# Adding gathered rows up on TensorE in steps of two chunks

## The chip, the cores and the metric

The kernel runs on one core of a Trainium2 chip, as one program without loops. Its time is the device time of one execution in microseconds; the number that counts is the median of several runs. The profile is that of one further execution.

## The reference

Two layers run over x of 4 batches, 1024 tokens and 128 channels. The first is a linear attention with a local-window attention and feed-forward behind it. The second, which the change touches, is a gathering attention: each token predicts a frequency and a phase, reads 33 pairs of neighbouring rows of its own batch, weights them by head and sums them up. A mixture of 8 experts follows. Cut to the part that matters (h = 8 heads of 16 channels, S = 33):

```
wave = silu(x @ wave_w.T + wave_b);  w = silu(x @ kernel_w.T + kernel_b)   # per token and head
pos  = clip(base + s_idx * freq_avg + phase_avg, 0, L - 1)
lo   = floor(pos);  hi = min(lo + 1, L - 1);  frac = pos - lo
g    = xh[b, lo] + frac * (xh[b, hi] - xh[b, lo])          # 33 rows per token
out  = einsum('blshd,blhs->blhd', g, w)                     # sum over the 33 samples
return silu(out @ out_w.T)
```

## The kernel before

Each batch has a first part (the first layer) and a second part (the gathering attention). The second part of a batch runs beside the first part of the next one; the last batch's runs beside the expert steps. Every engine goes through one list of steps in one order: `schedule` lays it out from hand-written times, and behind a time `TAIL_AT` the list is that of `tail_steps`, where `merge` deals the expert steps (`beside`) out evenly between the steps of the last second part. The last 12 steps of that part (`CLEAR`) and the rest of the expert steps follow unmixed.

The second part of a batch handles 8 tiles of 128 tokens; a tile has 11 chunks (`NCH`) of 3 samples (`SC`), so a batch has 88 chunks in two halves of 44 (`BCH`). A chunk n goes through three engines:

- GpSimd, `gather` (L711): three indirect DMAs, each of which fetches for 128 tokens the pair of rows of one sample from a table in DRAM into buffer n % 5 of `gat` (`GB` = 5). Ahead of them it waits through `chunk_added` until TensorE has added chunk n - 5 up. The step `("g", n)` on GpSimd issues the gather of chunk n + 4; the first four are issued with the positions. Once a tile, step `w` multiplies up the weights there.
- VectorE, step `("g", n)` (L1216): waits for the three DMAs and multiplies the 128x768 values of the buffer by their weights in place, then raises `c_prod`.
- TensorE, step `("acc", n)` (L1567): waits for `c_prod`, then six products of 128x128 with the identity, which turn the six blocks of the chunk and add them up in the PSUM bank `c0`; the last one raises `c_acc` (or, at the end of a half, marks the bank full).

In the list, the addition of a chunk stands `LAG` = 2 chunks behind its product, and its time is moved by `SUM_LAG`. After 44 chunks ScalarE copies the bank (`cT`), and TensorE multiplies it by the output weights (`co`). A table `SECOND_KEYS` says with which step a PSUM bank is taken; the bank of a half's sum is taken with the half's first addition.

The feed-forward of the first part stands at L1515 and L1524 on TensorE and L1154 on VectorE; the projections at L1467, ScalarE's copies of them at L828 and the norm on VectorE at L1120. The expert products stand at L1639 to L1644.

Of the kernel before, what the change touches and what calls it, by code (L numbers as in the profile page):

```python
# [14 lines left out]
P = 128  # L15
B, N, D = 4, 1024, 128
# [27 lines left out]
SC = 3  # L44
NCH = S // SC
CHUNKS = T * NCH
BCH = TB * NCH
GB = 5
LAG = 2
# [13 lines left out]
def plan(steps):  # L63

    where, nxt, turns = {}, {}, {}
    for part_, b, what, *a in steps:
        for key, pool in KEYS[part_][what](*a):
            i = nxt.get(pool, 0)
            bank = pool[i % len(pool)]
            nxt[pool] = i + 1  # L70
            where[(b, *key)] = (bank, turns.get(bank, 0))
            turns[bank] = turns.get(bank, 0) + 1
    return where, turns
# [67 lines left out]
def second_times():  # L141

    lag = {"acc": SUM_LAG, "cT": SUM_LAG + 0.05, "co": SUM_LAG + 0.1}
    steps, late, out = second_steps(), second_head(1), []
    for i, step in enumerate(steps[:HEAD]):
        out.append((NEXT_AT + (NEXT_GATHER - NEXT_AT) * i / HEAD, step))
    for i, step in enumerate(late):
        out.append((HEAD_AT + (GATHER_AT - HEAD_AT) * i / len(late), step))
    for what, *a in steps[HEAD:]:
        if (what, *a) not in late:  # L150
            n = when(what, *a)
            if n < AHEAD_CHUNKS:
                time = NEXT_GATHER + (NEXT_END - NEXT_GATHER) * n / AHEAD_CHUNKS
            else:
                time = GATHER_AT + (GATHER_END - GATHER_AT) * (n - AHEAD_CHUNKS) / (CHUNKS - AHEAD_CHUNKS)
            out.append((time + lag.get(what, 0), (what, *a)))
    return out


def schedule(e):  # L160

    out = []
    for b in range(B):
        out += [(PERIOD * b + time, ("first", b, *step)) for time, step in first_times(e)]
        out += [(PERIOD * b + time, ("second", b, *step)) for time, step in second_times() if b < B - 1 or time < TAIL_AT]
    return [step for _, step in sorted(out, key=lambda x: x[0])] + tail_steps()
# [9 lines left out]
def second_head(j):  # L176
    return [("x2t", j)] + [("wk", t) for t in range(TB * j, TB * (j + 1))] + [("pos", j)]


def second_steps():  # L180

    steps = second_head(0) + [("w", 0)]
    for n in range(CHUNKS + LAG):
        if n < CHUNKS:
            steps.append(("g", n))
            if n % NCH == NCH // 2 and n // NCH + 1 < T:
                steps.append(("w", n // NCH + 1))
        if n >= LAG:
            steps.append(("acc", n - LAG))
            if (n - LAG + 1) % BCH == 0:  # L190
                j = (n - LAG) // BCH
                steps += [("cT", j), ("co", j)]
        if n == HALF_TABLE - GB:
            steps += second_head(1)
    return steps
# [43 lines left out]
def tail_steps():  # L239
# [44 lines left out]
    "x2t": lambda j: [(("x2t", j), ("c1",) if j else PROJ)],  # L284
    "wk": lambda t: [(("wk", t), ("c1",) if t >= TB else PROJ)],
    "pos": lambda j: [], "w": lambda t: [], "g": lambda n: [], "cT": lambda j: [],
    "acc": lambda n: [(("sum", n // BCH), ("c0",))] if n % BCH == 0 else [],
    "co": lambda j: [(("co", j), ("c1",))],
}
MOE_BANKS = ("pa", "pb", "ta", "tb")  # L290
# [13 lines left out]
def build(nc, A):  # L304
    where, turns = plan(schedule("pe"))

    with ExitStack() as ctx:
        def sb(name, shape, dt=F32):
            return ctx.enter_context(nc.sbuf_tensor(name, shape, dt))


        psum = {n: ctx.enter_context(nc.psum_tensor(n, [P, BLK], F32)) for n in ("pa", "pb", "ta", "tb", "c0", "c1")}
# [17 lines left out]
        ident = sb("ident", [P, P])  # L330
# [41 lines left out]
        def part(which, *shape):  # L372
            n = 1
            for s in shape:
                n *= s
            at = used[which]
            used[which] = at + n
            v = (pool_c if which == "c" else pool_a)[:, at:at + n]
            if len(shape) == 1:
                return v  # L380
            names = " ".join(f"d{i}" for i in range(len(shape)))
            return v.rearrange(f"p ({names}) -> p {names}", **{f"d{i}": s for i, s in enumerate(shape)})
# [44 lines left out]
        gat = part("c", GB, SC, 2 * D)  # L427
# [66 lines left out]
        SEM = {n: ctx.enter_context(nc.semaphore(n)) for n in PER}  # L494
# [8 lines left out]
        def reach(eng, sem, value):  # L503

            if not isinstance(value, int) or value > 0:
                eng.wait_ge(sem, value)
                if not isinstance(value, int) and eng in (nc.gpsimd, nc.sync):
                    apart(eng)

        def apart(eng):  # L510

            eng.nop(nofuse=True)
# [5 lines left out]
        def wait_norm(eng, name, m, b):  # L518
            sem, n = norm(name, m)
            wait(eng, sem, b, n + 1)  # L520

        def wait(eng, name, b, n):

            reach(eng, SEM[name], b * PER[name] + n)
# [9 lines left out]
        def wait_drained(eng, key, b):  # L534

            if b >= 0:
                bank, n = where[(b, *key)]
                reach(eng, drained[bank], n + 1)

        def wait_free(eng, key, b):  # L540

            bank, n = where[(b, *key)]
            reach(eng, drained[bank], n)
            return psum[bank]

        def full(key, b):
            return filled[where[(b, *key)][0]]
# [789 lines left out]
        def _(pe):  # L1337
# [5 lines left out]
            mm = PE.matmul  # L1343

            def turn_tiles(out, src, n=TB):

                for i in range(n):
                    ins = PE.transpose(out[:, P * i:P * (i + 1)], src(i), ident[:])  # L1348
                return ins
# [180 lines left out]
            def scores(b, l, t):  # L1530
# [12 lines left out]
                                     keys, start=False, stop=(pr == PAIRS - 1), skip_group_check=True)  # L1543
                ins.then_inc(full(("S", l, t), b), 1)

            def second(b, what, *a):
                if what == "x2t":
                    j, = a
                    wait_norm(pe, "out", 6 + j, b)
                    out = wait_free(pe, ("x2t", j), b)  # L1550
                    turn_tiles(out, lambda i: x2[:, BLK * j + P * i:BLK * j + P * (i + 1)]).then_inc(full(("x2t", j), b), 1)
                elif what == "wk":
                    t, = a
                    out = wait_free(pe, ("wk", t), b)
                    mm(out[:, 0:CW], x2[:, P * t:P * (t + 1)], wc[:], start=True, stop=True).then_inc(full(("wk", t), b), 1)
                elif what == "acc":

                    n, = a
                    j, i = divmod(n, BCH)
                    if i == 0:  # L1560
                        wait_free(pe, ("sum", j), b)
                    out = psum[where[(b, "sum", j)][0]]
                    wait(pe, "c_prod", b, n + 1)
                    c = P * (i // NCH)
                    parts = [gat[:, n % GB, s, D * h:D * (h + 1)] for s in range(SC) for h in range(2)]
                    for k, x in enumerate(parts):
                        ins = mm(out[:, c:c + P], x, ident[:], start=(i == 0 and k == 0),  # L1567
                                 stop=(i == BCH - 1 and k == len(parts) - 1), is_transpose=True, skip_group_check=True)
                    ins.then_inc(SEM["c_acc"] if i < BCH - 1 else full(("sum", j), b), 1)
                elif what == "co":  # L1570
                    j, = a
                    wait_drained(pe, ("sum", j), b)
                    apart(pe)
                    out = wait_free(pe, ("co", j), b)
                    for i in range(TB):
                        ins = mm(out[:, P * i:P * (i + 1)], cT[:, P * i:P * (i + 1)], ow2[:], start=True, stop=True)
                    ins.then_inc(full(("co", j), b), 1)
# [36 lines left out]
            def expert(what, q):  # L1614
# [30 lines left out]
                ins.then_inc(moe_full(what, q), 1)  # L1645

            run(pe, first, second, moe)

            def final_tiles(g):
# [148 lines left out]
```

## Time and profile before

| | us |
|---|---|
| median of 3 runs | 2492.55 |
| lowest, highest | 2480.15, 2493.41 |
| the profiled execution | 2495.68 |
| its span | 2493.9 |
| TensorE busy | 1745.1 |
| VectorE busy | 1298.1 |
| GpSimd busy | 1150.7 |
| ScalarE busy | 973.6 |

The span begins with the first instruction and ends with the last; the rest of the execution's time lies around it. Busy time counts an engine's own work, not the issue of instructions or its waits. A row of the trace gives the start and the length of an instruction (or of several alike, x3), and in brackets how long its engine had idled before and what ended that: an operation, a DMA, the issue of the instruction, or "remote", which is a releaser that the profile does not name.

### The profile page before, as it was taken

How to read it: one execution, taken by the hardware profiler on the slowest of the kernel's cores; microseconds unless marked ns; L12 is line 12 of the kernel's file. 1: busy time of each engine (PE TensorE's matmuls, PEld its weight loads, DVE VectorE, ACT ScalarE, POOL GpSimd, SP SyncE). 2: the span in 40 equal slices, each digit the busy share in tenths (PEclk: the TensorE clock that was granted, in tenths of full speed). 3: DMA queues.
4: the chain of work that ended last, by engine and by line, in shares of the span. 5: the costliest groups of instructions: out<-in, count | busy, mean ns of one | idle time of the engine just before them, and what ended most of it. 6: DMA issues, size and time to landing. Idle time of an engine off the chain costs nothing.

```text
span 2493.9 us, 31061 instructions
## 1 busy us (share of the span) xinstructions
PE 1745.1 (70%) x11745; PEld 1124.4 (45%) x11753; DVE 1298.1 (52%) x2182; ACT 973.6 (39%) x2344; POOL 1150.7 (46%) x1136
## 2 busy tenths in 40 slices
PE   5676675646777766656767756567677657898867
PEld 3243342434444534434445434344445335666547
DVE  6655634556666635556567435555566343333333
ACT  3455553213444533134444631144345323343332
POOL 0000006476665335766556074765553355676620
PEclk8888987878899878878899888688888778998975
DMA  3000013233232222233223131332222242232311
GB/s 117 13 18 13 14 30 81 62 95 94 83 87 85 56 60 69 90 97 88 77 81 94 30 94 57 97 91 82 80 82 59 48 142 69 88 92 88 89 32 34
DMA packets 92374, 178.16 MB, mean 71 GB/s; under 512 B 21434, under 2 KB 49220, under 8 KB 91972
## 3 DMA queue, kind: packets, MB, share of 16 engines
q0 software_dynamic: 50688, 138.48, 19.9%
q1 hardware_dynamic: 41540, 37.70, 5.4%
q8 instruction: 95, 1.56, 0.3%
q14 instruction: 51, 0.42, 0.1%
HBM read 150.93 MB, written 8.92 MB: 64 GB/s over the span
## 4 chain that ended last, share of the span: by engine, by line
PE 35%; DVE 22%; ACT 13%; issue 11%; POOL 9%; another core or an unknown queue 8%; DMA 2%; SPq 0%; POOLq 0%; DVEq 0%; ACTq 0%
POOL pool_c L711 8%; PE c L1567 4%; ACT prob L852 4%; DVE pool_c L1216 3%; PE pb L1467 3%; PE pa L1467 2%; DVE ssq L1120 2%; DVE pool_a L1173 2%; PE tb L1348 2%; DVE nmax L1130 2%; PE sc L1632 2%; DMA pool_c<-rows_of_x,idx 2%; PE ta L1497 1%; ACT pool_a L763 1%
## 5 line engine op out<-in xcount | busy, mean ns | idle before, releaser
L711 POOL DMA_INDIRECT pool_c<-rows_of_x,idx x1056 | 1091.3, 1033 | 1236.2 <-DVE idx L1282 586.7
L1567 PE MATMUL c<-ident,pool_c 128*128 128x128 f32 x2112 | 344.9, 306 | 163.6 <-DVE pool_c L1216 113.1
L1567 PEld LDWEIGHTS c<-ident,pool_c 128*128 128x128 f32 x2112 | 283.2, 159 | 289.4 <-issue 191.3
L1216 DVE TENSOR_TENSOR pool_c<-pool_c 128x768 f32<-128x768 f32 x352 | 332.8, 957 | 151.9 <-DMA pool_c<-rows_of_x,idx 113.1
L852 ACT ACTIVATE prob<-sc,nmax 128x128 f32<-128x128 f32 x512 | 179.7, 377 | 233.5 <-DVE nmax L1130 190.5
L763 ACT COPY pool_a<-tb 128x512 f32<-128x512 f32 x188 | 111.3, 592 | 106.0 <-PE tb L1348 75.0
L1467 PE MATMUL pa<-wqkv,pool_a 128*128 128x512 f32 x192 | 124.1, 734 | 24.0 <-issue 7.7
L1467 PE MATMUL pb<-wqkv,pool_a 128*128 128x512 f32 x192 | 127.0, 750 | 15.5 <-ACT vring L763 5.9
L1120 DVE TENSOR_REDUCE ssq<-pool_a 128x16 f32<-128x1024 f32 x64 | 78.0, 1218 | 107.6 <-ACT pool_a L828 82.3
L1130 DVE TENSOR_REDUCE nmax<-sc 128x8 f32<-128x1024 f32 x64 | 78.1, 1221 | 97.9 <-remote 88.4
L1348 PE MATMUL tb<-ident,pool_a 128*128 128x128 f32 x544 | 106.6, 330 | 30.4 <-ACT pool_a L763 24.6
L1348 PEld LDWEIGHTS tb<-ident,pool_a 128*128 128x128 f32 x544 | 82.4, 175 | 91.4 <-issue 82.4
L1348 PE MATMUL ta<-ident,pool_a 128*128 128x128 f32 x288 | 59.4, 343 | 83.9 <-DVE pool_a L1143 62.2
L1497 PE MATMUL ta<-vring,pool_a 128*64 128x64 f32 x1024 | 94.4, 240 | 26.2 <-issue 25.9
L852 ACT ACTIVATION_READ_ACCUMULATOR prob<-sc,nmax 128x1 f32 x512 | 110.9, 217 | 0.0
L1497 PE MATMUL ta<-vmix,pool_a 128*64 128x64 f32 x1024 | 92.9, 239 | 15.9 <-issue 13.1
L1497 PEld LDWEIGHTS ta<-vmix,pool_a 128*64 128x64 f32 x1024 | 75.7, 148 | 34.8 <-issue 34.3
L1497 PEld LDWEIGHTS ta<-vring,pool_a 128*64 128x64 f32 x1024 | 76.3, 149 | 30.4 <-issue 30.4
L1515 PE MATMUL pb<-pool_a,w 128*128 128x512 f32 (+1 forms) x96 | 65.9, 776 | 33.2 <-ACT lnq L872 17.1
L1515 PE MATMUL pa<-pool_a,w 128*128 128x512 f32 (+1 forms) x96 | 65.2, 769 | 32.1 <-ACT lnq L872 18.6
L1348 PEld LDWEIGHTS ta<-ident,pool_a 128*128 128x128 f32 x288 | 41.7, 174 | 100.1 <-DVE pool_a L1143 71.9
L828 ACT ACTIVATE pool_a<-pb 128x512 f32<-128x512 f32 x64 | 38.3, 599 | 117.0 <-PE pb L1467 65.9
(414 smaller groups left out, 3355.8 us busy)
## 6 DMA issues: line engine op xcount, KB each, us to landing
pool_c<-rows_of_x,idx POOLq DMA_INDIRECT x1056
vmix<-vring SPq DMA_DIRECT2D x128, 128.0 KB
rows_of_x<-x2tok SPq DMA_DIRECT2D x16, 256.0 KB
xtok<-in_x SPq DMA_DIRECT2D x4, 512.0 KB, 5.2
x_of_all<-x2tok SPq DMA_DIRECT2D x8, 256.0 KB, 2.3
out<-pool_c SPq DMA_DIRECT2D x8, 256.0 KB, 2.6
wqkv<-in_wqkv SPq DMA_DIRECT2D x1, 1536.0 KB
xtok<-x_of_all SPq DMA_DIRECT2D x3, 512.0 KB
```

Of the source, the lines that this page charges most:

```text
L711: pool.indirect_dma_start(gat[:, n % GB, s, :], None, table, bass.IndirectOffsetOnAxis(ap=idx[:, t, SC * c + s:SC * c + s + 1], axis=0),). ...
L763: nc.scalar.copy(dst, src[:, :] if view is None else view(src)).then_inc(empty(key, b), 1)
L852: ins = nc.scalar.activation(prob[:, n % 2, pr, e, :], sc[:, e, P * pr:P * (pr + 1)], ACT.Exp, bias=nmax[:, n % 2, e, pr:pr + 1], accum_ou ...
L1120: V.tensor_reduce(ssq[:, t % 2, 0, :], sq[:, :, :].rearrange("p w (h d) -> p (w h) d", h=HB), AXX, ALU.add).then_inc(SEM["b_ss"], 1)
L1130: V.tensor_reduce(nmax[:, n % 2], sc[:, :, :].rearrange("p e (r k) -> p e r k", r=PAIRS), AXX, ALU.max, negate=True).then_inc(SEM["b_max"], 1)
L1173: V.tensor_tensor(qn[:, w], src[:, :].rearrange("p (h d) -> p h d", h=HB), ap3(ssq[:, t % 2, 1, HB * w:HB * (w + 1)], [[1, HB], [0, DH]]), ...
L1216: V.tensor_tensor(g4, g4, wv, ALU.mult).then_inc(SEM["c_prod"], 1)
L1348: ins = PE.transpose(out[:, P * i:P * (i + 1)], src(i), ident[:])
L1467: mm(out[:, :], hT[:, P * n:P * (n + 1)], wqkv[:, l, c:c + INNER], start=True, stop=True).then_inc(full(key, b), 1)
L1497: ins = mm(out[q, DH * (2 * pr + e):DH * (2 * pr + e + 1)], PT[:, n % 2, pr, e, q], v[:, 2 * pr + e, :], start=True, stop=True, skip_group ...
L1515: mm(out[0:w, :], w1[:, l, c:c + w], hn[:, :], start=True, stop=True).then_inc(full(key, b), 1)
L1567: ins = mm(out[:, c:c + P], x, ident[:], start=(i == 0 and k == 0), stop=(i == BCH - 1 and k == len(parts) - 1), is_transpose=True, skip_g ...
```

## The change

`second_steps` puts an addition into the list only for every odd chunk, at the place where that chunk's addition stood before. The step then adds the even chunk before it and the odd one, six products each, one behind the other. Each chunk still waits for its own product and raises its own count, now in a function `add_chunk` whose body is that of the former step. The bank of a half's sum is taken with chunk 1 of the half, since no step for chunk 0 is left. Gathers, products, buffers and all other steps keep their order; in `tail_steps` the list that `merge` mixes is shorter by the steps left out.

```diff
@@ -186,7 +186,8 @@
             if n % NCH == NCH // 2 and n // NCH + 1 < T:
                 steps.append(("w", n // NCH + 1))
         if n >= LAG:
-            steps.append(("acc", n - LAG))
+            if (n - LAG) % 2:
+                steps.append(("acc", n - LAG))
             if (n - LAG + 1) % BCH == 0:
                 j = (n - LAG) // BCH
                 steps += [("cT", j), ("co", j)]
@@ -284,7 +285,7 @@
     "x2t": lambda j: [(("x2t", j), ("c1",) if j else PROJ)],
     "wk": lambda t: [(("wk", t), ("c1",) if t >= TB else PROJ)],
     "pos": lambda j: [], "w": lambda t: [], "g": lambda n: [], "cT": lambda j: [],
-    "acc": lambda n: [(("sum", n // BCH), ("c0",))] if n % BCH == 0 else [],
+    "acc": lambda n: [(("sum", n // BCH), ("c0",))] if n % BCH == 1 else [],
     "co": lambda j: [(("co", j), ("c1",))],
 }
 MOE_BANKS = ("pa", "pb", "ta", "tb")
@@ -1543,6 +1544,20 @@
                                      keys, start=False, stop=(pr == PAIRS - 1), skip_group_check=True)
                 ins.then_inc(full(("S", l, t), b), 1)
 
+            def add_chunk(b, n):
+
+                j, i = divmod(n, BCH)
+                if i == 0:
+                    wait_free(pe, ("sum", j), b)
+                out = psum[where[(b, "sum", j)][0]]
+                wait(pe, "c_prod", b, n + 1)
+                c = P * (i // NCH)
+                parts = [gat[:, n % GB, s, D * h:D * (h + 1)] for s in range(SC) for h in range(2)]
+                for k, x in enumerate(parts):
+                    ins = mm(out[:, c:c + P], x, ident[:], start=(i == 0 and k == 0),
+                             stop=(i == BCH - 1 and k == len(parts) - 1), is_transpose=True, skip_group_check=True)
+                ins.then_inc(SEM["c_acc"] if i < BCH - 1 else full(("sum", j), b), 1)
+
             def second(b, what, *a):
                 if what == "x2t":
                     j, = a
@@ -1555,18 +1570,8 @@
                     mm(out[:, 0:CW], x2[:, P * t:P * (t + 1)], wc[:], start=True, stop=True).then_inc(full(("wk", t), b), 1)
                 elif what == "acc":
 
-                    n, = a
-                    j, i = divmod(n, BCH)
-                    if i == 0:
-                        wait_free(pe, ("sum", j), b)
-                    out = psum[where[(b, "sum", j)][0]]
-                    wait(pe, "c_prod", b, n + 1)
-                    c = P * (i // NCH)
-                    parts = [gat[:, n % GB, s, D * h:D * (h + 1)] for s in range(SC) for h in range(2)]
-                    for k, x in enumerate(parts):
-                        ins = mm(out[:, c:c + P], x, ident[:], start=(i == 0 and k == 0),
-                                 stop=(i == BCH - 1 and k == len(parts) - 1), is_transpose=True, skip_group_check=True)
-                    ins.then_inc(SEM["c_acc"] if i < BCH - 1 else full(("sum", j), b), 1)
+                    for n in (a[0] - 1, a[0]):
+                        add_chunk(b, n)
                 elif what == "co":
                     j, = a
                     wait_drained(pe, ("sum", j), b)
```

## Rows read from the trace of the kernel before

**Rows 1.** The page: busy time of one engine, and the chain's shares by engine.

```profile
PE 1745.1 (70%) x11745; PEld 1124.4 (45%) x11753; DVE 1298.1 (52%) x2182; ACT 973.6 (39%) x2344; POOL 1150.7 (46%) x1136
...
PE 35%; DVE 22%; ACT 13%; issue 11%; POOL 9%; another core or an unknown queue 8%; DMA 2%; SPq 0%; POOLq 0%; DVEq 0%; ACTq 0%
```

**Rows 2.** The page's costliest group: busy us, mean ns | idle before.

```profile
L711 POOL DMA_INDIRECT pool_c<-rows_of_x,idx x1056 | 1091.3, 1033 | 1236.2 <-DVE idx L1282 586.7
```

**Rows 3.** Waits of the whole span: us in total, times, longest us.

```profile
POOL pool_c L711 <- PE c L1567: 275.5, 84, 15.1
...
PE c L1567 <- DVE pool_c L1216: 113.1, 29, 12.6
```

**Rows 4.** Timeline of TensorE, 386 to 421: start us, us, what.

```profile
400.99 1.54 PE L1567 MATMUL c<-ident,pool_c 128*128 128x128 f32 x6 [11.61 <-DVE pool_c L1216]
...
412.05 1.47 PE L1567 MATMUL c<-ident,pool_c 128*128 128x128 f32 x12
413.36 0.60 PE L1348 MATMUL pb<-ident,xtok 128*128 128x128 f32 x4
```

**Rows 5.** Timeline of TensorE in the tail, from 2335.

```profile
2340.93 0.82 PE L1567 MATMUL c<-ident,pool_c 128*128 128x128 f32 x6
2341.59 1.02 PE L1639 MATMUL pa<-pool_a,rot 128*128 128x512 f32 x2
```

**Rows 6.** Timeline of VectorE, 398 to 421.

```profile
405.98 0.75 DVE L1154 SCALAR_TENSOR_TENSOR up<-pb,cols,lnq 128x512 f32<-128x512 f32 x1 [3.31 <-PE pb L1515]
...
420.07 0.96 DVE L1216 TENSOR_TENSOR pool_c<-pool_c 128x768 f32<-128x768 f32 x1 [3.94 <-DMA pool_c<-rows_of_x,idx]
```

**Rows 7.** Timeline of GpSimd at the opening's gathers, 455 to 480.

```profile
458.18 0.94 POOL L711 DMA_INDIRECT pool_c<-rows_of_x,idx  x1 [12.97 <-PE c L1567]
...
468.64 0.94 POOL L711 DMA_INDIRECT pool_c<-rows_of_x,idx  x1 [7.02 <-PE c L1567]
...
474.49 0.94 POOL L711 DMA_INDIRECT pool_c<-rows_of_x,idx  x1 [2.11 <-PE c L1567]
475.73 1.60 POOL L711 DMA_INDIRECT pool_c<-rows_of_x,idx  x1 [0.30 <-issue]
```

**Rows 8.** Timeline of three engines at the exit, 526 to 545.

```profile
527.12 1.91 PE L1467 MATMUL pb<-wqkv,pool_a 128*128 128x512 f32 x2
...
532.08 0.96 DVE L1216 TENSOR_TENSOR pool_c<-pool_c 128x768 f32<-128x768 f32 x1 [1.76 <-DMA pool_c<-rows_of_x,idx]
...
538.12 0.60 ACT L828 ACTIVATE pool_a<-pb 128x512 f32<-128x512 f32 x1 [18.09 <-remote]
...
542.20 1.22 DVE L1120 TENSOR_REDUCE ssq<-pool_a 128x16 f32<-128x1024 f32 x1 [9.16 <-issue]
```

**Rows 9.** Timeline of GpSimd and VectorE in the middle, 655 to 690.

```profile
659.36 0.98 POOL L711 DMA_INDIRECT pool_c<-rows_of_x,idx  x1 [3.89 <-PE c L1567]
...
683.58 0.95 DVE L1216 TENSOR_TENSOR pool_c<-pool_c 128x768 f32<-128x768 f32 x1
```

**Rows 10.** Windows: stretch, us, busy of PE PEld DVE ACT POOL, clock, DMA, GB/s.

```profile
383.00:909.00 526.00, 358.28 (x2564) 228.16 (x2566) 297.37 (x490) 205.44 (x522) 293.43 (x281) 0.84 0.28 79
...
2077.00:2394.00 317.00, 270.12 (x1509) 198.61 (x1508) 105.79 (x142) 112.12 (x177) 212.87 (x219) 0.90 0.30 87
```

**Rows 11.** Waits in the tail, 2077 to 2394: us in total, times, longest.

```profile
DVE pool_c L1216 <- DMA pool_c<-rows_of_x,idx: 43.5, 22, 5.1
...
POOL pool_c L711 <- remote: 30.4, 15, 3.1
...
POOL pool_c L711 <- PE c L1567: 22.7, 11, 11.3
```

**Rows 12.** Timeline of TensorE: an early addition of the tail, the last ones.

```profile
2093.75 0.82 PE L1567 MATMUL c<-ident,pool_c 128*128 128x128 f32 x6
...
2381.79 5.43 PE L1567 MATMUL c<-ident,pool_c 128*128 128x128 f32 x30
2392.28 1.54 PE L1567 MATMUL c<-ident,pool_c 128*128 128x128 f32 x6 [5.05 <-DVE pool_c L1216]
```

## The prediction

> **What bounds the kernel now.** I read the shares of the page and its chain first. No engine is full: GpSimd (POOL) works 1150.7 of the 2493.9 us span, and the chain that ended last passes from engine to engine, 35% TensorE, 22% VectorE, 8% waits whose releaser the profile does not name [rows 1]. So the time is set by hand-overs, and next come the page's costliest group, the gathers, and the two steps behind each: 1056 indirect gathers of 1033 ns on POOL, three to a chunk [rows 2], one product of 0.95 us on VectorE [rows 9] and six turning products on TensorE. The waits by line show the loop that these three form [rows 3]: POOL stood 275.5 us for additions of TensorE (84 times), and TensorE 113.1 us for products (29 times). The ring has five buffers (GB), and a gather of chunk n + 5 waits for the addition of chunk n. Two stretches decide what a later addition costs: the opening of a batch's second part, where POOL waits for TensorE, and the tail after the last first part, where POOL alone is busy 212.87 of 317 us, and with 0.3 us of issue in front of most gathers hardly rests [rows 7, 10].
>
> **Fewer switches on TensorE.** The change removes no matmul: 176 pairs of twelve replace 352 groups of six, and TensorE's own records price the packing. Six take 0.82 us busy, twelve 1.47, so a pair would save 2 x 0.82 - 1.47 = 0.17 us, or 176 x 0.17 = 30 us of busy time in all, of which the chain's TensorE share would bring 0.35 x 30 = 10 us to the end [rows 1, 4, 5]. But from start to start six take 2341.59 - 2340.93 = 0.66 us and twelve 413.36 - 412.05 = 1.31: twice 0.66 is 1.32, and the next instruction would go no sooner [rows 4, 5]. The starts are what the next work sees; I take -5, between 0 and -10. (At the lower clock six take 1.54 us busy [rows 4]; nothing in the change touches that.)
>
> Starts that come 0.66 us apart leave no gap for packing to win. The Trainium skill, page "TensorE: Matmul & The Clock Gate", section "Step-by-step: what each phase is for", says that TensorE's queue pulls weight loads ahead of matmuls under way, so a group's loads already lie behind the work before it; that speaks against this change. By that rule the packing is worth nothing, and the forecast would be 5 us later, 2514; the starts agree with it, the busy times do not.
>
> **Waits that TensorE no longer has.** The wait for the even chunk's product moves back to just before the odd one's; steps of the other part between them go earlier. At a batch's opening TensorE stands 11.61 us for product 0 [rows 4], and behind it stands a feed-forward step for which VectorE then waits 3.31 us [rows 6]. Now that step goes ahead of the pair. But the products that follow run dry on gathers anyway (3.94 us for a DMA [rows 6]), so the gain is swallowed there: 0, bound -3.3 x 4 = -13. Elsewhere a freed even wait brings the odd one forward to the same product time; no gain is taken.
>
> **Buffers come free later: the opening.** Each even chunk's addition is now issued with the odd one behind it, so gather n + 5 of an even n starts later; the odd one's place is as before. No other step of any engine's list moves here; POOL's gathers stand in the same order with the same waits. In the opening POOL waits 12.97, 7.02 and 2.11 us for the additions that release chunks 14, 15 and 16 (at 458.18, 468.64 and 474.49), then runs almost without a pause [rows 7]. By the list, additions 10 and 11 become one step, so chunks 15 and 16 are both released at the place of 11, near 474.5, and the run behind them is late by one chunk, 3 gathers x (0.95 + 0.30) = 3.75 us, say 4. The run's end sets products such as the one at 532.08, but what is next there, the norm on VectorE at 542.20, waited 9.16 us and for ScalarE, which itself starts at 538.12 on a signal without a name [rows 8]. So those 4 us mostly lie under 9 us of cover: 2 for each of three batches, +6, between 0 and 3 x 4 = 12.
>
> **Buffers come free later: the middle.** Between a batch's opening and its end POOL is far ahead: the gather at 659.36 is of the chunk (54) that VectorE takes up only at 683.58 [rows 9]. An addition later by a chunk's time, 4 us, is hidden by these 20 us: 0. If that cover goes, each such place costs what the gathers of one chunk take, 4 us; I carry no bound of its own for it beyond the rival on signals below.
>
> **Buffers come free later: the tail.** Here the 239 expert steps are dealt out evenly between the steps of the last second part, and that list becomes shorter by its even additions. By the two lists, seven expert steps lay between the issue of an addition and that of the product on the buffer it released (addition 74, product 79); now it is four. The additions at 2093.75 and 2340.93 are 19 and 74, with 180 expert steps between them: 247.2 / 180 = 1.37 us each [rows 5, 12]. So seven steps gave 9.6 us, four give 5.5. The need is 0.3 + 3.45 of gathers (three of 0.95 with two issues of 0.30), and 1.8 to land (the lone product at 532.08 started 1.76 us after idling on its DMA; I use that idle as an estimate of the landing): 5.5 [rows 7, 8]. The margin falls from 4 us to none. Steps vary, so about half of the pairs will be short and VectorE will stand at the product, with the expert steps of its list queued behind it, and TensorE and ScalarE behind those. That wait is there already, 43.5 us in 22 pieces; what can grow is what POOL now rests between gathers, 30.4 + 22.7 = 53 us [rows 11]. I take a quarter, +13, between 0 (POOL keeps up, its rests only move) and +53 (all of it comes on top).
>
> **The end.** The expert steps run out before the last five or six chunks. Before, TensorE was at chunk 82 with its expert work behind it near 2382 and the last addition ended at 2392.28 + 1.54 = 2393.8 [rows 12]. With pairs, gathers of 85, 86 and 87 stand behind the last expert step where two did: three chunks x 3.75 = 11.25, + 1.8 + 0.95 + 1.5 = 15.5 us against the 11.8 between those two times: +3, between 0 and +4.
>
> **Sum**, against the profiled execution of 2495.7 us: -5 + 0 + 6 + 0 + 13 + 3 = +17, so 2512.7. That execution lies 3 us above the median of the runs, 2492.55; from the median the forecast is 2509. The bounds: all gains and no costs -10 - 13 = -23 (rival B has a larger one), no gains and all costs 12 + 53 + 4 = +69; they will not all fall on one side.
>
> **The rivals.**
> *A, forecast, 2509* (its own range 2497 to 2525): the ring is in effect one buffer shorter and the tail feels it. For it: the tail's rests and the arithmetic of four steps. Against: only a part of the tail's chain is the gathers.
>
> *B, faster, 2472*: half of TensorE's waits for products go. Of its 113.1 us [rows 3] half belong to even chunks, 56; at the 35% that TensorE has in the chain 0.35 x 56 = 20 us come through to the end. With the full 10 us of packing and the opening and the end at their sizes, but the tail at none, that is -20 - 10 + 6 + 3 = -21. It decides if the first part's steps, set free ahead of a pair, are what the batch waits for. For it: TensorE has the largest share of the chain. Against: the waits sit where gathers are late, and the pair waits for the later one.
>
> *C, no change, 2492*: rests and covers swallow both sides; every delay lies under POOL's rests and the 9 us of the exit. For it: no work is added or removed.
>
> *D, much slower, 2534*: waits without a named releaser grow. They are 8% of the chain, 200 us [rows 1]. While POOL gathers, what TensorE has done is seen late: the matmuls begun at 527.12 last 1.91 us, and ScalarE starts on them at 538.12, 9.1 us behind [rows 8]. Pairs release two chunks at once, so POOL would rest half as often and work twice as long; an eighth more of these 200 us is +25, on top of A's 2509 that makes 2534. Against: the same rests, merged, may let more signals through.
>
> That the change does not do what it says is not a case: the order is laid down when the program is built, and both chunks stand in one step.
>
> **How the numbers follow.** A 0.40, B 0.23, C 0.20, D 0.17. The likeliest is A: 2509 us. The range reaches from just below B's middle to above D's, 2470 to 2541, which leaves out the outer half of B (0.11) and about half of D (0.08). A measurement of this kernel can tell about 0.5%, 12.5 us, from no change: faster is under 2480, slower over 2505. B gives faster 0.23; C and the third of A below 2505 give the same, 0.20 + 0.13 = 0.33; the rest is slower, 0.27 + 0.17 = 0.44.
>
> **What would show it.** Packing: twelve matmuls of 1.47 us in each place, and whether the start behind a pair comes 1.31 us after it. Opening: the gathers of chunks 15 and 16 back to back near 474, and the norm of 542.20 later by 0 to 4. Tail: VectorE's wait for the gathers' DMA over 43.5 us, and the stretch longer than 317 us. Late signals: ScalarE's start at the exit more than 9 us behind its matmuls, and a share of unnamed releasers in the chain above 8%. I am wrong if the tail is not longer although its waits moved, or if the stretch of the first overlapped batch, 526 us from opening to opening [rows 10], moves by more than 5 us.

## The result, and the profile after

Ten runs of the changed kernel have a median of 2516.41 us, ten of the kernel before 2489.64: slower, by a ratio of 1.0123 with a 95% interval of 1.0095 to 1.015. The profiled execution took 2524.13 us against 2495.68. The forecast was 2509 from a base of 2492.55, so +0.7% where +1.2% came; the way was right and the time inside the range, but the places were not those of the sum. A sign that the prediction had named for being wrong came too: the stretch of the first overlapped batch moved by more than 5 us (by 7.2, below).

The page after, with the lines of [rows 1] and [rows 2]:

```profile
PE 1786.4 (71%) x11745; PEld 1145.5 (45%) x11753; DVE 1302.1 (52%) x2182; ACT 975.5 (39%) x2344; POOL 1141.7 (45%) x1136
...
PE 36%; DVE 18%; ACT 13%; POOL 13%; issue 13%; another core or an unknown queue 6%; DMA 2%; SPq 0%; POOLq 0%; DVEq 0%; ACTq 0%
...
L1217 DVE TENSOR_TENSOR pool_c<-pool_c 128x768 f32<-128x768 f32 x352 | 332.7, 953 | 258.6 <-DMA pool_c<-rows_of_x,idx 220.2
L1557 PE MATMUL c<-ident,pool_c 128*128 128x128 f32 x2112 | 325.7, 307 | 148.8 <-DVE pool_c L1217 114.3
```

As many matmuls as before keep TensorE busy 41.3 us longer (1745.1 before). GpSimd's share of the chain rose from 9 to 13%, that of unnamed releasers fell from 8 to 6.

Waits of the whole span after, answering to [rows 3] (us in total, times, longest):

```profile
POOL pool_c L712 <- PE c L1557: 351.0, 74, 13.7
...
DVE pool_c L1217 <- DMA pool_c<-rows_of_x,idx: 220.2, 95, 5.1
...
PE c L1557 <- DVE pool_c L1217: 114.3, 35, 11.3
...
POOL pool_c L712 <- remote: 49.9, 26, 3.0
```

GpSimd stands longer but less often for additions (275.5 us in 84 pieces before), and TensorE still stands as long for products (113.1 before): waits were merged, not saved.

Where the time went is read from windows that run from the first gather of each second part to that of the next, and for the last batch to its last product. First the kernel before, then the changed one (stretch, us, busy time of PE, PEld, DVE, ACT, POOL, granted clock as a share of full speed, DMA share, GB/s):

```profile
383.16:909.08 525.92, 358.28 (x2564) 228.16 (x2566) 297.37 (x490) 205.36 (x522) 293.43 (x281) 0.84 0.28 79
909.08:1435.12 526.04, 355.07 (x2564) 225.96 (x2566) 299.16 (x490) 205.54 (x523) 290.36 (x282) 0.84 0.28 79
1435.12:1970.45 535.33, 369.88 (x2564) 234.38 (x2566) 298.00 (x490) 204.49 (x521) 289.89 (x282) 0.82 0.28 76
1970.45:2392.22 421.77, 322.59 (x1710) 229.67 (x1710) 153.01 (x219) 140.97 (x218) 272.39 (x280) 0.85 0.33 93
```

```profile
384.32:917.41 533.09, 367.77 (x2564) 230.63 (x2566) 299.70 (x490) 205.64 (x522) 288.20 (x282) 0.82 0.28 78
917.41:1456.71 539.30, 374.59 (x2564) 238.40 (x2566) 299.67 (x490) 206.19 (x522) 288.64 (x281) 0.81 0.28 77
1456.71:1992.65 535.94, 370.56 (x2564) 234.45 (x2566) 299.57 (x490) 205.09 (x522) 288.26 (x281) 0.81 0.28 76
1992.65:2421.18 428.53, 331.31 (x1710) 233.42 (x1710) 152.45 (x219) 140.89 (x218) 271.98 (x280) 0.85 0.33 92
```

The three overlapped batches are 7.2, 13.3 and 0.6 us longer, 21 together, the last one 6.8. TensorE has the same matmuls in each and is busy 9.5, 19.5 and 0.7 us longer in the first three, at a lower granted clock. Time and clock go together here, also in the kernel before, whose third batch (0.82) is 9 us longer than its first two with the same work; which of the two leads, these rows do not say. One profile of each is little for such differences, so the runs below decide by their ratios.

In the opening the change did what its list says, only earlier. GpSimd after, answering to [rows 7]:

```profile
468.82 0.95 POOL L712 DMA_INDIRECT pool_c<-rows_of_x,idx  x1 [5.52 <-PE c L1557]
...
473.08 0.94 POOL L712 DMA_INDIRECT pool_c<-rows_of_x,idx  x1 [0.30 <-issue]
```

Chunks 15 and 16 are released together and gathered back to back, but at 468.8 and not near 474.5. And the exit, answering to [rows 8], comes earlier too:

```profile
520.40 2.05 PE L1468 MATMUL pb<-wqkv,pool_a 128*128 128x512 f32 x2 [0.26 <-issue]
...
523.13 0.60 ACT L829 ACTIVATE pool_a<-pb 128x512 f32<-128x512 f32 x1 [5.01 <-PE pb L1468]
...
533.54 1.21 DVE L1121 TENSOR_REDUCE ssq<-pool_a 128x16 f32<-128x1024 f32 x1
```

The projection is no longer queued behind the wait for chunk 26: it starts at 520.40 instead of 527.12, ScalarE follows 0.7 us after its end instead of 9.1, and the norm is 8.7 us earlier. All of that, and more, is given back further on in the batch. The same norm in the second and third batch, before and after:

```profile
1067.56 1.22 DVE L1120 TENSOR_REDUCE ssq<-pool_a 128x16 f32<-128x1024 f32 x1 [9.07 <-ACT pool_a L828]
...
1597.10 1.22 DVE L1120 TENSOR_REDUCE ssq<-pool_a 128x16 f32<-128x1024 f32 x1 [10.38 <-issue]
```

```profile
1066.76 1.21 DVE L1121 TENSOR_REDUCE ssq<-pool_a 128x16 f32<-128x1024 f32 x1
...
1605.08 1.21 DVE L1121 TENSOR_REDUCE ssq<-pool_a 128x16 f32<-128x1024 f32 x1
```

Counted from the batch's first gather, the norm comes after 149.2, 149.3 and 148.4 us, where it came after 159.0, 158.5 and 162.0. From there to the next first gather it takes 383.9, 390.0 and 387.6 us, where it took 366.9, 367.6 and 373.4. So the three batches gain 32.6 us up to the norm and lose 53.6 behind it. Part of the gain is chance: in the execution of the late release in the last batch alone (below), whose first three batches have the steps of the kernel before, the norm comes after 154.0, 157.8 and 152.6 us; against that one the gain is 17.4 us and the loss 48.5.

In the tail the row that was to grow did, from the 43.5 us in 22 pieces of [rows 11] (same stretch, 2100 to 2424):

```profile
DVE pool_c L1217 <- DMA pool_c<-rows_of_x,idx: 111.2, 45, 4.3
...
POOL pool_c L712 <- PE c L1557: 39.0, 14, 9.0
...
POOL pool_c L712 <- remote: 19.8, 9, 2.7
```

GpSimd's rests there, 53.1 us before, are 58.8 now: they were not used up, and the stretch grew only by 7.

### The profile page after: what moved, and what is told of

Its sections match the earlier page's. It is cut to its first block, busy times and chain, and to the rows that moved or that the text cites. A ratio compares the mean times of both kernels' runs of the same rounds, so it can differ in the third digit from the quotient of the medians.

```text
span 2522.3 us, 31061 instructions
## 1 busy us (share of the span) xinstructions
PE 1786.4 (71%) x11745; PEld 1145.5 (45%) x11753; DVE 1302.1 (52%) x2182; ACT 975.5 (39%) x2344; POOL 1141.7 (45%) x1136
## 4 chain that ended last, share of the span: by engine, by line
PE 36%; DVE 18%; ACT 13%; POOL 13%; issue 13%; another core or an unknown queue 6%; DMA 2%; SPq 0%; POOLq 0%; DVEq 0%; ACTq 0%
POOL pool_c L712 12%; PE c L1557 4%; ACT prob L853 4%; PE pa L1468 3%; PE pb L1468 3%; DVE pool_c L1217 2%; PE tb L1349 2%; DVE pool_a L1174 2%; DVE ssq L1121 2%; DVE nmax L1131 2%; PE sc L1637 2%; PE ta L1349 2%; DMA pool_c<-rows_of_x,idx 2%; ACT pool_a L764 2%
## 5 line engine op out<-in xcount | busy, mean ns | idle before, releaser
L1217 DVE TENSOR_TENSOR pool_c<-pool_c 128x768 f32<-128x768 f32 x352 | 332.7, 953 | 258.6 <-DMA pool_c<-rows_of_x,idx 220.2
L1557 PE MATMUL c<-ident,pool_c 128*128 128x128 f32 x2112 | 325.7, 307 | 148.8 <-DVE pool_c L1217 114.3
L764 ACT COPY pool_a<-tb 128x512 f32<-128x512 f32 x188 | 111.2, 592 | 100.0 <-PE tb L1349 72.3
L1543 PE MATMUL sc<-keyT,pool_a 64*64 64x128 f32 x2048 | 78.2, 280 | 10.1 <-issue 9.9
```

The costliest lines, as they stand in the source:

```text
L764: nc.scalar.copy(dst, src[:, :] if view is None else view(src)).then_inc(empty(key, b), 1)
L1217: V.tensor_tensor(g4, g4, wv, ALU.mult).then_inc(SEM["c_prod"], 1)
L1543: ins = mm(out[HALF * half:HALF * (half + 1), e, P * pr:P * (pr + 1)], qTs[rows, t % 2, pr, HALF * half:HALF * (half + 1)], keys, start=Fa ...
```

## The experiments

Each was timed in five rounds against the kernel before on the same chip; a ratio above 1 is slower. The theories: R, buffers that come free later cost the time; P, twelve products in one place stand in the way of first-part work; C, TensorE, with its additions bunched, is granted the slow clock for longer; S, buffers that come free two at a time cost by themselves, first thought of as long runs of gathers behind which TensorE's signals come late.

**Late release alone.** Single additions at their old places; only the gathers wait as with pairs:

```diff
         def chunk_added(eng, b, n):
+            n |= 1
```

> The kernel before, with single additions at their old places, in which a gather waits for the addition of the odd chunk of the pair whose buffer it takes (so buffers come free as late as with pairs). Theory R (buffers that come free later cost the time): about the time of pairs, 2510 to 2520 us, ratio 1.008 to 1.015. Theory C (TensorE, with its additions bunched, is granted the slow clock more often, 0.817 against 0.833): no change, ratio 0.998 to 1.003, granted clock 0.83. Theory P (twelve products in one place stand in front of first-part work that sets the end): no change, ratio 0.998 to 1.003.

1.010 (1.0073 to 1.0128). Without any bunching on TensorE most of the loss is there. The waits are those of pairs as well, with the product's wait for the DMA at 212.2 us:

```profile
POOL pool_c L712 <- PE c L1568: 313.6, 74, 12.3
...
DVE pool_c L1217 <- DMA pool_c<-rows_of_x,idx: 212.2, 94, 4.9
```

So P and C are not the whole of it. The granted clock has a median of 0.8285 over the executions, that of the kernel before on the same chip 0.830: this loss comes with the clock nearly where it was. The exit of the first batch:

```profile
522.33 1.92 PE L1468 MATMUL pb<-wqkv,pool_a 128*128 128x512 f32 x2
...
528.38 0.60 ACT L829 ACTIVATE pool_a<-pb 128x512 f32<-128x512 f32 x1 [13.07 <-remote]
...
529.50 1.22 DVE L1121 TENSOR_REDUCE ssq<-pool_a 128x16 f32<-128x1024 f32 x1 [1.23 <-ACT pool_a L829]
```

The projection still stands behind the addition of chunk 26 here, and yet the norms come as early as with pairs: 149.8, 150.5 and 149.2 us after the first gather. So the gain up to the norm does not need the wait that pairs no longer have. Behind the norm the three batches lose 32.1 us, against 53.6 with pairs. Whether the loss is lateness (R) was open, and six buffers and an earlier pair were to tell.

**The same in the last batch alone**, with `if b == B - 1:` ahead of that line:

> The kernel before, single additions, where only the gathers of the last batch's second part wait for the odd addition of each pair. If the loss of the late release is the tail's: 1.003 to 1.006 of the time before (8 to 15 us), and the overlapped batches as they were. If it is that of the overlapped batches: ratio 0.998 to 1.001.

1.0062 (1.0034 to 1.009): by the two ratios somewhat more than half of the late release's 1.0% arises in the last second part, though each has an error of 0.3. The profile of the late release agrees: its last batch takes 431.15 us, 9.4 more than before, and the three overlapped ones together 2.1 more.

**Pairs, and singles, with six buffers; pairs one chunk earlier.** The edits (those of six buffers are made to either kernel; the third makes room, and a form without it, with 10400 in place of 10144, did not fit and gave no time):

```diff
-GB = 5
+GB = 6
...
-        SIZE_A, SIZE_C = 11264, 9632
+        SIZE_A, SIZE_C = 11264, 10144
...
-        v8 = sb("v8", [E_, D])
+        v8 = cT[0:E_, 0:D]
```

```diff
-LAG = 2
+LAG = 1
```

> The changed kernel with six gather buffers in place of five, so that no buffer of a pair comes free later than a single one did with five. Theory R (buffers that come free later cost the time): the loss is gone, ratio 0.990 to 1.002. Theory P (twelve products in one place stand in front of first-part work that sets the end): the loss stays, ratio 1.008 to 1.013.

> The kernel before with six gather buffers, the control for pairs with six. R: ratio 0.985 to 1.0, faster or the same, and pairs with six are behind it by less than five-buffer pairs are behind the kernel before. P: ratio 0.998 to 1.002, and pairs with six stay 1.0% or more behind it.

> The changed kernel with each pair one chunk earlier in the lists (LAG 1 in place of 2): the even addition stands where it stood in the kernel before, the odd one a chunk earlier, so no buffer comes free later than before. R: the loss is gone, ratio 0.99 to 1.003, VectorE's wait for the gathers' DMA falls from 220 to 115 us or less. P: the loss stays, ratio 1.006 to 1.015.

Pairs with six: 1.0182 (1.0144 to 1.0219). Singles with six: 0.9984 (0.996 to 1.0009). Pairs a chunk earlier: 1.0146 (1.0105 to 1.0187). By the order of the lists no buffer is late in either form of pairs, and the loss stays: R, as I had put it, fell. (For pairs a chunk earlier R had also named a wait for the DMA of 115 us or less; it was 143.8, so that run is the weaker of the two.) Why pairs lose more with six buffers than with five, no run shows. In pairs with six the product's wait for the DMA is even shorter than before the change (113.1), and the time is longer all the same, so that wait is not what costs:

```profile
POOL pool_c L712 <- PE c L1557: 328.3, 72, 13.4
...
DVE pool_c L1217 <- DMA pool_c<-rows_of_x,idx: 79.9, 40, 4.4
...
POOL pool_c L712 <- remote: 51.6, 28, 3.6
```

**Two at a time, and not late.** Singles with six buffers and `n |= 1` in `chunk_added`:

> Single additions with six buffers, where a gather waits for the odd addition of the pair: a buffer comes free no later than in the kernel before (a spare one covers the delay), but two come free at once. Theory R (lateness): no loss, ratio 0.996 to 1.003. Theory S (buffers that come free two at a time make GpSimd gather in longer runs, behind which TensorE's signals come late): the loss is there, ratio 1.007 to 1.013. Theory P (bunched products on TensorE): no loss, 0.996 to 1.003.

1.0094 (1.0069 to 1.0119), against 0.9984 for singles with six: 1.1% for nothing but the release of buffers in twos, as S expects and R and P don't. Its three overlapped batches took 536.52, 532.54 and 535.17 us at granted clocks of 0.83, 0.84 and 0.83, those of singles with six 529.61, 524.92 and 525.95 at 0.84, 0.83 and 0.83: in these executions the loss is there without a lower clock. Its profile shows one thing that such runs of gathers do. TensorE, GpSimd and VectorE around a score step, first of this kernel, then of singles with six at the same step:

```profile
806.32 0.95 POOL L712 DMA_INDIRECT pool_c<-rows_of_x,idx  x1 [0.30 <-issue]
...
807.94 1.50 PE L1543 MATMUL sc<-keyT,pool_a 64*64 64x128 f32 x29
...
809.91 0.29 PE L1543 MATMUL sc<-keyT,pool_a 64*64 64x128 f32 x1 [0.48 <-issue]
...
811.29 0.38 PE L1543 MATMUL sc<-keyT,pool_a 64*64 64x128 f32 x2 [1.09 <-issue]
...
811.38 0.95 POOL L712 DMA_INDIRECT pool_c<-rows_of_x,idx  x1 [0.30 <-issue]
...
814.39 1.23 DVE L1131 TENSOR_REDUCE nmax<-sc 128x8 f32<-128x1024 f32 x1 [3.56 <-remote]
```

```profile
803.58 0.95 POOL L711 DMA_INDIRECT pool_c<-rows_of_x,idx  x1 [0.30 <-issue]
...
803.93 1.09 PE L1542 MATMUL sc<-keyT,pool_a 64*64 64x128 f32 x28
...
805.79 0.49 PE L1542 MATMUL sc<-keyT,pool_a 64*64 64x128 f32 x4 [0.77 <-issue]
...
806.06 0.95 POOL L711 DMA_INDIRECT pool_c<-rows_of_x,idx  x1 [1.53 <-remote]
...
808.25 1.22 DVE L1130 TENSOR_REDUCE nmax<-sc 128x8 f32<-128x1024 f32 x1 [1.42 <-remote]
```

Where the run of gathers goes on, the last three of 32 products come in drops, after gaps of 0.5 and 1.1 us, and VectorE starts 6.45 us after the first of them; where it ends at 804.5, there is one gap of 0.8 us, and VectorE starts 4.32 us after. That is one place. Over the three overlapped batches, TensorE's idle time that no releaser ends ("issue") is 146.9 us here and 110.7 in singles with six. A rest for GpSimd was to show whether it is the cause.

**Rests for GpSimd.** First a small memset ahead of each even chunk's gathers, then one large enough to be a rest, in the first three batches, in pairs and in singles:

```diff
+                if n % 2 == 0:
+                    nc.gpsimd.memset(scratch[:, b * CHUNKS + n:b * CHUNKS + n + 2], 0.0)
```

```diff
+                if n % 2 == 0 and b < B - 1:
+                    k = BCH * b + n // 2
+                    nc.gpsimd.memset(scratch[:], 0.0).then_inc(rested, 1)
+                    pool.wait_ge(rested, k + 1)
```

> The changed kernel with one small memset (128x2) on GpSimd in front of the gathers of each even chunk, which breaks up each run of two chunks. S: signals come through in the pause, ratio 1.002 to 1.009, below the 1.0123 of pairs. R and P: the pause only costs, ratio 1.012 to 1.016.

> The changed kernel with a real rest on GpSimd in front of the gathers of each even chunk of the first three batches: a memset of 128x432 into a spare tile whose completion GpSimd waits for (132 of them; the 128x2 one of the run before lay inside the 0.30 us of issue and left the gathers 1.25 us apart). Theory S (long runs of gathers hold up TensorE and its signals): the overlapped batches get back what they lost, ratio 1.002 to 1.008 against 1.0123 for pairs. Theories R and P: the rest only makes buffers later, ratio 1.012 to 1.02.

> The kernel before, single additions, with the same rest in the same places. S: its runs of gathers are broken up too, no loss or a gain, ratio 0.994 to 1.001. R: GpSimd's gathers come later by the rest, ratio 1.002 to 1.01. P: no change, 0.998 to 1.002.

The small one is no test. It lies in the issue time, and the gathers around it are 1.25 us apart as ever:

```profile
487.52 0.95 POOL L715 DMA_INDIRECT pool_c<-rows_of_x,idx  x1 [0.30 <-issue]
488.47 0.11 POOL L712 MEMSET scratch<- 128x2 f32 x1
488.77 0.95 POOL L715 DMA_INDIRECT pool_c<-rows_of_x,idx  x1 [0.19 <-issue]
```

So its 1.0089 (1.0054 to 1.0123) is pairs once more, as near as the intervals tell. With the large one (0.48 us each) pairs stand at 1.0129 (1.0094 to 1.0163) and singles at 1.0002 (0.9971 to 1.0033). With the rests no run of gathers is longer than six (8.5 us), where pairs have runs of up to 27 (37.1 us). TensorE's idle time that no releaser ends falls with that, from 137.8 us in the three overlapped batches of pairs to 82.5, but these batches last 1609.0 us against 1608.3. So a rest of half a microsecond thins out the drops and gives no time back, and in singles it costs nothing: S in its first form, through late signals, got no support. A gain could still hide behind VectorE's wait for the DMA, which rose from 220.2 to 258.5 us. Longer rests were not tried.

**Pacing by products.** Pairs with six, where a gather also waits for an earlier product:

```diff
+                if n >= GB - 1:
+                    wait(pool, "c_prod", b, n - 2)
```

> Pairs with six buffers, where the gather of chunk n also waits for the product of chunk n - 3, so that GpSimd is let go one chunk at a time again. S: the loss of pairs with six (1.018) is mostly gone, ratio 1.0 to 1.006, and GpSimd's runs of gathers are shorter. P: the loss stays, ratio 1.012 to 1.02.

1.0273 (1.0221 to 1.0325), worse than either theory. The wait that was to set the pace became GpSimd's main one within the ring, with 395.6 us; nothing on S or P follows from it.

**Extra work for TensorE, in pairs and in singles.** Six products of zeros, added to the same sum, at each place from which pairs took an addition (168 places, since the first chunk of a half has none; the tail's expert steps are then dealt out as in the kernel before), and the same in front of the even additions of singles:

```diff
+                elif what == "fill":
+                    j, i = divmod(a[0], BCH)
+                    if i:
+                        out = psum[where[(b, "sum", j)][0]]
+                        for k in range(2 * SC):
+                            mm(out[:, 0:P], zeros[:], ident[:], start=False, stop=False, is_transpose=True, skip_group_check=True)
```

> The changed kernel with six extra products of a tile of zeros, added to the same sum, at each place from which an even addition was taken (172 x 6 products that change nothing but TensorE's activity there, and the expert steps of the tail dealt out as before). C: the granted clock is back at 0.83 and the time falls from 2516 to 2490 to 2505 us, ratio 1.0 to 1.006. R: 2510 to 2525 us, ratio 1.008 to 1.014. P: more work stands in the way, 2520 to 2560 us, ratio 1.012 to 1.028.

> The kernel before, single additions, with the same six products of a tile of zeros in front of each even addition as in the run of pairs with the extra products (172 x 6, the control for it; that run stood at 1.0169 with a granted clock of 0.843). Theory C (pairs cost because TensorE is granted the slow clock for longer): with the clock held up by the extra work, single and pairs cost the same, ratio 1.012 to 1.020. Theory S' (buffers that come free two at a time cost by themselves, whatever the clock): the extra work costs 0.2 to 0.7% alone, ratio 1.002 to 1.007, and pairs stay 1.0 to 1.4% behind it.

Pairs 1.0169 (1.0137 to 1.0201), singles 1.0127 (1.0103 to 1.0151). The extra work is dear, 1.3% in singles, and at first sight the first run speaks against C. Its control weakens that: 1.23% between pairs and singles have become 0.4%, with an error of about 0.4. The three overlapped batches as one window each, pairs without and with the extra work, then singles with it:

```profile
384.32:1992.65 1608.33, 1112.91 (x7692) 703.48 (x7698) 898.94 (x1470) 616.92 (x1564) 865.10 (x843) 0.82 0.28 77
```

```profile
386.53:1977.81 1591.28, 1167.64 (x8454) 777.13 (x8454) 900.99 (x1470) 617.88 (x1564) 864.92 (x844) 0.85 0.28 78
```

```profile
385.68:1976.68 1591.00, 1134.19 (x8454) 755.91 (x8454) 897.58 (x1470) 618.09 (x1565) 872.38 (x843) 0.87 0.28 78
```

With the extra work (756 products in these batches) pairs and singles are level there, and each of these two executions lies 8 to 9 us below the median of its kernel. (Singles without it took 525.92 + 526.04 + 535.33 = 1587.3.) That pairs with it are 17 us shorter there than without says little: that execution of pairs lies 8 us above its median, and by the ratios the extra work made pairs longer, from 1.0123 to 1.0169. Of the 7.6 us by which the execution of pairs with the extra work is longer than that of singles with it, 6.4 lie in the last batch.

That the two are level is what C expects of these batches. But P can explain it too: with the extra work singles have twelve products in the even places and six in the odd ones, pairs six and twelve, and singles with twelve in one place cost 1.27%, about as much as pairs. So these two runs do not part C from P.

## Why the prediction was right or wrong

The way, slower, and the range held. The sum of +17 us stands against +28.4 between the profiled executions, and its terms missed both ways. That the time still fell into the range is in part luck: most of the loss came out of a stretch whose term was 0, and a term of +6 came out as a gain.

*Packing, -5.* The mechanism was read rightly: behind twelve products that begin at 411.35 the next work starts at 412.66, the forecast 1.31 us. That is the rule that I weighed from the Trainium skill (page "TensorE: Matmul & The Clock Gate", "Step-by-step: what each phase is for"), and its value of nothing is the better one. The group's busy time fell by 19 us (344.9 to 325.7 over 2112 products), and the next start came no sooner for it.

*Waits that TensorE no longer has, 0.* Right at the first pair: the feed-forward step goes ahead, and the product that was to swallow the gain comes at 420.31 instead of 420.07. At the exit the projection was freed of a wait and the norm came 8.7 us earlier, but the norm is as early in singles released late, whose projection was not freed: no gain is shown to come from this term.

*The opening, +6.* Wrong in sign: up to the norm the three batches are shorter, by 32.6 us or, against the other execution of the old steps, by 17.4. The two gathers are back to back as forecast, but the pair's step itself came earlier, which the estimate had fixed at its old time. And the 9 us that I took for cover were ScalarE's late start, which is 9.1 us behind the projection before and 0.7 after (4.1 in singles released late); why is open.

*The middle, 0.* This is the step that failed. I had priced only gathers that land too late, and against that the cover of 20 us holds: between 565 and 868 us VectorE has no wait for the gathers' DMA in the changed kernel at all. Yet behind the norm the three batches lost 53.6 us (48.5 against the other execution), 21 more than they had gained up to it. Two things that were in no term go with that loss. Buffers freed in twos cost 1.1% even where none is late, and 32.1 of the 53.6 us are there in singles released late; by which path is open. The rest comes with the bunching. The granted clock of TensorE, which I set aside with "nothing in the change touches that", fell from 0.833 to 0.817 in pairs and only to 0.828 in singles released late. Whether that clock costs the time or only marks longer waits, and what twelve products in one place cost by themselves, stays open.

*The tail and the end, +13 and +3.* Right in sign and in the wait that grows (43.5 to 111.2 us), too high in size: +6.8 in all. I let GpSimd's rests pay for it, and they did not shrink. That late singles in the last batch alone cost 0.62%, some 15 us, suggests that the term was of the right order for the release. But the profile of that run, its fastest execution, has only 6.5 us more there (428.29 against 421.77), so which of the two figures holds is open.

*The rivals.* B expected the steps set free ahead of a pair to gain; the one seen to go ahead gains nothing that reaches the product behind it (420.31 against 420.07). D's mark, a larger share of unnamed releasers, fell instead of rising.

On the clock, the same page of the Trainium skill says under "HAM oscillation — how this bites in real kernels" that a TensorE which waits between bursts falls back to the slow clock and begins the next burst cold. The runs with extra work agree as to the clock: with work in place of waits its median over the executions was 0.844 against 0.820 in pairs, and 0.8465 against 0.830 in singles. What the clock is worth in time they do not show.

What is shown: releasing two buffers at a time costs about 1%, with and without a spare buffer, and with five buffers it accounts for most of pairs' 1.23%. The wait for the gathers' DMA is not what costs, since with six buffers it is shorter than before the change (79.9 us in pairs and 78.5 in singles released in twos, against 113.1) and the time longer. Lateness is not needed for the loss. What is not: by which path the release in twos costs, and what bunching adds and why. With six buffers it adds 0.9% to the release (1.0182 against 1.0094), with five 0.2%, within the error, and C and P both fit.

## What to carry to other kernels

Merging two small steps of one engine merges what they release: count the buffers that come free at once and look at the engine that takes them, even where none comes late. Small products that lie in TensorE's gaps may hold up its clock; before moving them, read the granted clock stretch by stretch and price the work around them at both levels. An experiment with extra work needs its control, and the control has to keep the rivals apart: alone it read as a refutation of C here, and beside its control it fitted C and P alike. And a term of 0 deserves a bound: the stretch that had it lost some 50 us here, where the whole forecast was 17.

## What the runs showed of the hardware

A memset of 128x2 on GpSimd between two indirect gathers took 0.11 us and moved nothing, since the gathers stay 1.25 us apart. 1008 more products on TensorE, 161 us of busy time, lengthened the kernel by about 1.3%, some 31 us, and went with a granted clock of 0.857 against 0.833 in the profiled executions. And TensorE's matmuls come in drops above all during long runs of gathers. Take as a run gathers with less than 0.45 us between them: in the three overlapped batches of the kernel before, 83 of the 115 us that TensorE idles with no releaser shown lie in the 647 us that are more than 3 us into a run, and 32 in the other 941.
